# Latent attention: the up-projections of five of six units as three fp32r products of high and low parts

**Trace summary.** How to read it: one execution, slowest core, us unless ns; L and a number is a source line. 1 busy time by engine, 2 the same in 40 slices (tenths; PEclk the granted TensorE clock), 3 DMA queues, 4 the chain that set the end, 5 groups by cost and what they waited for, 6 DMA issues and landing times. The chain is left out here.

```text
span 1060.4 us, 27661 instructions
## 1 busy us (share of the span) xinstructions
PE 960.9 (91%) x11072; PEld 740.1 (70%) x11072; DVE 603.8 (57%) x1295; ACT 528.8 (50%) x948; POOL 335.1 (32%) x433
## 2 busy tenths in 40 slices
PE   7989988899999899898998799999888998998876
PEld 6878766777777667687887644444677777777744
DVE  4566756766666379845663724322565665543477
ACT  3444648565666299734452155555223334433347
POOL 1212320555553000111313324443255453532202
PEclk9999998999999999989998899999999999989998
DMA  6200030200000100001111953222320000000001
GB/s 229 85 2 2 3 116 11 84 2 2 0 0 1 41 8 1 1 4 46 30 31 55 402 205 68 41 42 29 96 88 3 2 2 2 3 2 3 1 1 47
DMA packets 24601, 47.50 MB, mean 45 GB/s; under 512 B 4752, under 2 KB 16390, under 8 KB 23843
## 3 DMA queue, kind: packets, MB, share of 16 engines
q1 hardware_dynamic: 20147, 39.09, 10.7%
q0 software_dynamic: 4336, 6.74, 3.4%
HBM read 38.35 MB, written 7.47 MB: 43 GB/s over the span
## 5 line engine op out<-in xcount | busy, mean ns | idle before, releaser
L163 PE MATMUL psum<-ident 128*128 128x128 f32 x736 | 105.9, 296 | 6.4 <-PEq L128 6.4
L163 PEld LDWEIGHTS psum<-ident 128*128 128x128 f32 x736 | 97.8, 208 | 12.1 <-issue 9.1
L2940 PE MATMUL psum<-L2f_EW,weights_even 128*64 x176 | 81.9, 609 | 0.9 <-issue 0.9
L2941 PE MATMUL psum<-L2f_W,weights_even 128*64 128x512 f32 x176 | 81.9, 610 | 0.0
L2579 POOL DMA_INDIRECT expert_sums<-weights_even,L2f_target x20 | 35.0, 1751 | 76.6 <-DVE weights_even L2821 69.8
L2834 DVE TENSOR_TENSOR weights_even<-psum,weights_even 128x512 f32<-128x512 f32 x22 | 15.2, 692 | 71.1 <-PE psum L2941 69.1
L1117 PE MATMUL psum<-L_cT,weights_odd 128*128 128x222 f32 (+1 forms) x192 | 42.8, 352 | 12.4 <-DVE L_by_sin L1004 10.5
L2940 PEld LDWEIGHTS psum<-L2f_EW,weights_even 128*64 128x64 f32 x176 | 22.7, 138 | 43.6 <-issue 43.6
L451 ACT ACTIVATE L_PT<-psum 101x296 f32<-101x296 f32 x64 | 26.9, 421 | 50.5 <-PE psum L660 50.4
L936 ACT ACTIVATE L_U<-psum 128x592 f32<-128x592 f32 x32 | 21.2, 663 | 57.8 <-PE psum L1168 57.8
L2633 ACT ACTIVATE L2f_W<-L2f_EW 128x1024 f32 x44 | 46.3, 1052 | 6.7 <-PE psum L2941 6.1
(11 more groups left out here) (508 smaller groups left out, 2661.1 us busy)
## 6 DMA issues: line engine op xcount, KB each, us to landing
L2f_EW<-experts SPq DMA_DIRECT2D x24, 512.0 KB, 12.6
weights_even<-L_w SPq DMA_DIRECT2D x4, 1024.0 KB
all_patches<-patches SPq DMA_DIRECT2D x10, 333.0 KB, 6.4
expert_sums<-L_blank SPq DMA_DIRECT2D x1, 1184.0 KB
weights_odd<-L_wo SPq DMA_DIRECT2D x1, 1024.0 KB
expert_rows<-X SPq DMA_DIRECT2D x5, 192.0 KB
expert_sums<-X SPq DMA_DIRECT2D x5, 192.0 KB
weights_even<-tok_w SPq DMA_DIRECT2D x3, 256.0 KB, 3.9
```

Of the source, the lines that this page charges most:

```text
L163: core.nc.tensor.matmul(core.bank(bank)[:, at:at + 128], core.ident[:, :], core.ident[:, :], start=True, stop=True)
L2940: nc.tensor.matmul(core.bank(bank)[PAIR[0], :], xsT[:, j % 2, c, PAIR[0]], own, start=c == 0, stop=c == KD - 1)
L2941: mm = nc.tensor.matmul(core.bank(bank)[PAIR[1], :], xsT[:, j % 2, c, PAIR[1]], cols(W1[:, part], KD, NF)[:, c], start=c == 0, stop=c == K ...
```

**Timings so far.**

| what | value |
|---|---|
| time, median of 3 (us) | 1063.62 (1057.65 to 1063.94) |
| profiled execution, its time / its span (us) | 1062.26 / 1060.4 |
| TensorE busy, share of the span | 960.9 us, 91% |
| VectorE, ScalarE, GpSimd busy | 57%, 50%, 32% |
| mean granted TensorE clock | 0.969 |
| this stage, 770 to 962 us: TensorE / VectorE / ScalarE busy (us of 192) | 170.7 / 104.5 / 70.2 |

**Computes.**

```python
def _L3_attn(x, w_down_q, w_down_kv, w_up_q, w_up_k, w_up_v, w_out, ln_scale, ln_bias):
    h = (x - mu) * rsqrt(var + LN_EPS) * ln_scale + ln_bias
    c_q = h @ w_down_q.T                  # 256 -> 128
    c_kv = h @ w_down_kv.T                # 256 -> 128
    q = (c_q @ w_up_q.T)                  # 128 -> 16 heads x 64   (up-projection)
    k = (c_kv @ w_up_k.T)                 # 128 -> 16 heads x 64   (up-projection)
    v = (c_kv @ w_up_v.T)
    q, k = rope(q), rope(k)               # pairs (e, o) -> (e cos - o sin, e sin + o cos)
    attn = softmax(q k^T / 8)
    out = (attn @ v) @ w_out.T + x
```

**Patch.**

`cT` and the two weights `wuq` and `wuk` are also kept as fp32r pairs: high is the value rounded to fp32r, by a ScalarE copy, and low is the rest, by a VectorE subtraction. A step of units 1 to 5 is, for each of its two outputs, three fp32r products accumulated in PSUM: high by high, high by low and low by high. Unit 0 keeps its fp32 products. The weights are split once, at the start of the stage; each unit's latents once.

```diff
+        c_high, c_low = sb("c_high", [128, 2, 2, NC2], F32R), sb("c_low", [128, 2, 2, NC2], F32R)
+        wu_high, wu_low = sb("wu_high", [128, 2, 1024], F32R), sb("wu_low", [128, 2, 1024], F32R)
...
 # ScalarE, c_out(u)
+                    if u:
+                        act.wait_ge(c_done, u + 1)
+                        nc.scalar.activation(c_high[:, u % 2, :, 0:width(u)], cT[:, u % 2, :, 0:width(u)], ACT.Copy).then_inc(c_rounded, 1)
...
                 c_out(0)
+                for n, wu in enumerate((wuq, wuk)):
+                    nc.scalar.activation(wu_high[:, n], wu, ACT.Copy).then_inc(w_rounded, 1)
                 x_T(1)
...
 # VectorE
+                def split_c(u):
+                    dve.wait_ge(c_rounded, u)
+                    nc.vector.tensor_tensor(c_low[:, u % 2, :, 0:width(u)], cT[:, u % 2, :, 0:width(u)], c_high[:, u % 2, :, 0:width(u)],
+                                            ALU.subtract).then_inc(c_split, 1)
...
                 nc.vector.memset(core.psum[32:64, S0:S0 + 2, 0:8 * T], 0.0).then_inc(gaps_set, 1)
+                for n, wu in enumerate((wuq, wuk)):
+                    dve.wait_ge(w_rounded, n + 1)
+                    nc.vector.tensor_tensor(wu_low[:, n], wu, wu_high[:, n], ALU.subtract).then_inc(w_split, 1)
+                split_c(1)
                 input_stats(2)
                 for s in range(NP + 1):
                     u, k = unit_of(s), s % 3
                     todo = turns(s)
+                    if todo and k == 0 and u:
+                        split_c(u + 1)
                     if s < NP:
                         shift(s)
...
 # TensorE, up(u, n)
-                    wu = wuq if n < 4 else wuk
+                    if u:
+                        pe.wait_ge(c_split, u)
+                        pe.wait_ge(w_split, n // 4 + 1)
                     for h in range(2):
-                        mm = nc.tensor.matmul(bank[:, h * NC2:h * NC2 + width(u)], wu[:, (2 * g + h) * 128:(2 * g + h + 1) * 128],
-                                              cT[:, u % 2, n // 4, 0:width(u)], start=True, stop=True)
+                        out, piece = bank[:, h * NC2:h * NC2 + width(u)], slice((2 * g + h) * 128, (2 * g + h + 1) * 128)
+                        if u:
+                            mm = split_matmul(core, out, [x[:, n // 4, piece] for x in (wu_high, wu_low)],
+                                              [x[:, u % 2, n // 4, 0:width(u)] for x in (c_high, c_low)], True, True)
+                        else:
+                            mm = nc.tensor.matmul(out, (wuq, wuk)[n // 4][:, piece], cT[:, u % 2, n // 4, 0:width(u)], start=True, stop=True)
```

More of the change, by code:

```diff
@@ L811, in latent_attention @@
             "pt_ps pt_done u_ps u_done o_ps oT_done y_ps z_done var_ready norm_done zeroed gaps_set")
+        w_rounded, w_split, c_rounded, c_split = st.sems("w_rounded w_split c_rounded c_split")
         p_scales, p_scaled, p_quantised, pT_ps, pT_done = st.sems("p_scales p_scaled p_quantised pT_ps pT_done")
```

**After the run.** Run time went up by 1.3%.

| | before | after |
|---|---|---|
| time, median (us) | 1060.84 (4 executions, 1057.65 to 1063.94) | 1076.57 (4 executions, 1065.41 to 1081.29) |
| ratio after / before | | 1.0127, 95% interval 1.0083 to 1.0170 |
| profiled execution, time / span (us) | 1062.26 / 1060.4 | 1072.71 / 1070.7 |
| mean granted TensorE clock, profiled execution | 0.969 | 0.961 |
| TensorE / VectorE / ScalarE / GpSimd busy (us) | 960.9 / 603.8 / 528.8 / 335.1 | 967.2 / 608.5 / 533.2 / 338.1 |

The change made the kernel slower by 1.3%, about 13 us. The four executions after had mean granted clocks of 0.961, 0.947, 0.950 and 0.967 and took 1072.7, 1080.4, 1081.3 and 1065.4 us: a lower clock goes, by and large, with a longer time. The ratio is the one on record with its interval; the plain quotient of the two medians is 1.0148.

What follows compares the result with a forecast made beforehand. The prediction took TensorE to bound the latent attention stage. Steps net -0.8 us, splits plus 0.5 to 1 us or nothing: about 1062.8 us, range 1057.5 to 1067; chances: faster 0.02, within 1% 0.89, slower 0.09.

Steps and rivals of the forecast that it cites:

- The pace of an fp32r step: Up-projections, units 1 to 5: six products about 0.70 us, 0.08 less per full-unit step; 2.6 us back, last unit costs 1.8.
- The rival named for a slower kernel: Up-projections: fp32r under 256 columns at fp32's 0.37 us; six products 2.2 us, about 1110 us total; chance of slower 0.09.
- the sum: Latent attention stage: -0.8 us net from TensorE's steps, plus 0.5 to 1 us for splits, or nothing: about 1062.8 us.
- The second failed step: Stage start: two weight subtractions at about 1.35 us and one of 0.6 nearly fit VectorE's 3.20 us before the first maximum.
- the splits of the latents: Later splits of 0.5 to 0.6 us, five times before a maximum; perhaps 1 us leaks in all.
- The copies on ScalarE: Stage start: two weight copies, 2.2 us each or less, fit ScalarE's idle 4.76 us before the second transposed input.
- the 0.5 to 1 us that the sum sets down for the splits: Latent attention stage: time added for the splitting work, 0.5 to 1 us, or nothing.
- The range: Whole kernel: the time was forecast to lie from 1057.5 to 1067 us.

**Why the prediction was wrong.**

The forecast was 1062.8 us, with a chance of 0.89 that the time stays within 1%; the kernel took 1076.57 us, 1.3% more than before. The main cause is TensorE's granted clock: with three fp32r products in the place of each fp32 product it is at 1.2 GHz for longer. With only the fp32r steps in the kernel, and no stall at its start, it took 0.67% more (7 us) at a mean clock of 0.960, against 0.967 of the kernel before beside it. With a useless fp32 product put in front of each of those steps the clock was at 0.965. The second cause is a stall at the start of the stage: with the weight subtractions alone added to the kernel before, it took 0.33% or 3.5 us more. Together they make 10.6 us of the 12 to 13.5. That the fp32r steps lower the clock is shown; why they do is not.

Point by point:

- **The pace of an fp32r step was right.** The forecast said that the products would start about 0.12 us apart, bound by their weight loads, and that six would cost 0.70 us against 0.78 for the fp32 step in a full unit and 0.48 in the last one. Measured: 0.11 us apart at 222 as at 74 columns, 0.67 us for six. That weight loads set this pace fits the equal distance at both widths, but is inferred. So the steps' own arithmetic gives 3.5 - 1.5 = 2.0 us back, where the forecast had 0.8. The kernel with the fp32r steps alone was 1.73 us ahead of the kernel before by the ninth pair. The rival named for a slower kernel, fp32r below 256 columns at fp32's pace and about 1110 us, didn't come: 0.11 us, not 0.37.
- **What failed first was that the sum had no term for the clock.** It added up TensorE's durations at full clock and took a shorter step for a saving. In the last pairs the kernel before was at 1.2 GHz for 6.7 us at a stretch in its profiled execution, and with the fp32r steps alone for 13.6 us; that execution had another 10.2 us in the full units, where the kernel before had none. The kernel before took 1054.3 us at a mean clock of 0.977 and 1069.9 us at 0.960, about 9 us for 0.01, or 7.7 us by a line through all its executions. At that rate the 0.007 that the fp32r steps lose are worth 5 to 6 us of their 7, more than the 3.5 us that the shorter steps could save. The last unit is the costliest part: there a step takes 0.67 in place of 0.48 us, and with only its eight steps in fp32r the kernel took 0.52% more at a clock of 0.961.
- **Why fp32r steps lower the clock stays open.** "A shorter step leaves TensorE less to do" doesn't explain it alone: in the last unit the steps are longer, and TensorE's waits over the stage (797 to 960 us) add up to 13.6 us before, 13.4 with the fp32r steps alone and 13.5 with the last unit only. The useless products brought them down to 9.1 us and the clock up to 0.965, but they were fp32 products, so more work and another kind of product aren't told apart. The Trainium skill, "TensorE: Matmul & The Clock Gate", "What's actually happening", says that the throttled state is the default and activity is what releases it. The runs agree in direction: a mean clock of 0.960 without the added work, 0.965 with it.
- **The second failed step was that the weight subtractions would fit into VectorE's idle time and cost nothing.** VectorE had that time; the estimate of their length was even generous (2.33 us for both against 2.7). But the subtractions, which read two operands from SBUF, slowed GpSimd: its last combine took 3.40 us in place of 0.57, the first scores waited for it, TensorE idled 2.37 us, and behind that the clock was at 1.2 GHz for 6.8 us. With the subtractions put behind that combine it took 0.57 us again, and the idle time and the low clock behind it were gone. With the subtractions alone added to the kernel before, it took 2.87 us. The Trainium skill, "GPSIMD Engine Reference", "1. Specifications", names the interfaces to SBUF as shared with VectorE, with contention from VectorE instructions that have two SBUF inputs. The trace agrees: 3.40 us against 0.57.
- **That the splits of the latents cost little was right, as far as it can be told.** All splitting without the stall and with fp32 products took 0.21% more, interval from 0.07% less to 0.50% more (5 us), against about 1 us forecast.
- **The copies on ScalarE were hidden,** as forecast: 1.99 us for both weights, and 3.54 us of idle time left behind them.
- **The forecast time counts the splits as nothing.** From 1063.6 us, -0.8 gives 1062.8; with the 0.5 to 1 us that the sum sets down for the splits it is 1063.3 to 1063.8. Against the miss this is small.
- **The range was too narrow.** Equal executions of the kernel before lay between 1054 and 1071 us, by their clock; a range of 9.5 us had no room for that, nor for any loss of clock.

What stays open besides: with only the four full units in fp32r the ratio was 1.0030, interval 0.9993 to 1.0068, without two executions at low clocks, and 1.0047 with them, so it isn't settled whether these steps are free or cost some clock as well. One run points the other way from the account above: the changed kernel with all its splits and its stall but fp32 products was 1.23% up in four executions, as slow as the changed kernel. Its interval, 0.31 to 2.15%, holds the 0.5% that the stall and the splits make by the larger measurements, so it doesn't overturn them. And the parts were measured one by one on three chips; that they add up is only shown within about 4 us.

**What to carry to other kernels.**

Where TensorE's clock is near falling, price a change on TensorE by the clock as well. By an estimate, a stretch at 1.2 GHz costs half its length where TensorE is the bound, 3.4 us for one of 6.8 us and 6.8 us for one of 13.6 us; a step that is 0.1 us shorter has to be repeated many times to pay for one. Narrow products deserve most care: they start no closer together than wide ones (0.11 us at 74 as at 222 columns), so the step of six in place of four records went from 0.48 to 0.67 us before any clock was lost. A new VectorE instruction on SBUF operands is not free because VectorE is idle; look at what GpSimd does at that moment and who waits for it, and place it behind. When executions of one kernel scatter by 1.5%, compare a dozen of them, with their clocks, before reading anything out of one trace.

**What was unexpected of the hardware.**

- fp32r products with a 128x128 stationary operand started 0.11 us apart with 222 and with 74 moving columns.
- A pair of fp32 subtractions on VectorE (2.33 us, two SBUF inputs), with the latents' subtraction of 0.60 us right behind, stretched a GpSimd operation of 0.57 us to 3.40 us. Where only the weights' subtractions ran, it took 2.87 us. The GpSimd record had begun 0.11 us before the subtractions (its spans are rough), and VectorE's took no longer for it: 2.33 us, against 2.36 us with the combine out of the way.
- TensorE's waits between 797 and 960 us were as long, 13.6 and 13.5 us, in the profiled executions of the kernel before and of the one with only the last unit in fp32r, though their mean clocks were 0.969 and 0.957.
- The same program's mean granted clock lay between 0.960 and 0.977 from one execution to the next on one chip, and its time between 1054.3 and 1069.9 us with it.
